# A two-layer network on one core: statistics moved by four steps, VectorE's small operations put together, gathers issued in pairs, and set-up and end rearranged

## The chip, the cores and the metric

The kernel runs on one core of one Trainium2 chip. The metric is the device time of one launch in microseconds (us), as the median of several runs. TensorE (PE in the profile), VectorE (DVE), ScalarE (ACT), GpSimd (POOL) and SyncE (SP) run each its own list of instructions and wait for one another through semaphores. Nothing but these lists and waits sets the order.

## The reference, cut to what matters

The input x has 16 images of 512 channels and 64 x 64 pixels, float32. Two layers follow one another, each added to its own input:

```python
x = x + layer0(gn(x), negative_dict)       # gn: mean and variance of 16 channels x 4096 pixels
x = x + layer1(gn(x), w_dw, w_pw, ...)
# layer0, per pixel f of 512 channels: sim = f/|f| . d/|d| for 512 rows d
#   f if the best (1 - sim)/2 is not under 0.625, else the dictionary row with the best sim
# layer1: sign(x) -> 3x3 depthwise convolution with sign(w_dw) -> batch norm
#         -> sign -> 1x1 convolution with sign(w_pw) -> batch norm
```

## The kernel before, in words

An image is 8 blocks of 512 pixels (`BLOCKS` = 128 in all), a block is 4 tiles t of 128 pixels, and the channels are 4 chunks k of 128. The program is one list of `TOTAL` = 544 steps, 32 for each image and 32 more; step = 4 g + t, and s is the step within its image. Every engine runs its own share of a step in the order written in its loop, so a late engine delays the others only through a wait. `X` holds two images in two slots.

Layer 0 of block g, tile t. ScalarE makes the normalised chunk (`norm_chunk`, L479), its float16 upper part (`high`, L486) and its squares (`square`, L493) of block g + 1. GpSimd makes the lower part (`low`, L390) and adds the squares (`add_squares`, L383). TensorE multiplies with the dictionary (`products`, L886 to L888, 12 matmuls a step) and, at t = 3, transposes the sums of squares (`norms`, L872). VectorE reduces these (`take_norm`, L699), takes the best product (`top`, L704) and its index (`where`, L709), and at the end of step t = 3 chooses the rows of the whole block (`choose`, L717 to L723). GpSimd then gathers the block's rows from a table in HBM with four indirect DMAs (`gather`, L421), all at t = 0 of the next block. At the t = 3 after that TensorE spreads the mask (`spread_kept`, L899) and transposes the rows back (`transpose_back`, L910), one chunk a step; VectorE selects (`keep`, L731) and adds (`residual`, L739).

Layer 1 of an image runs one image later. It has 16 units (pairs of row bands of one channel chunk), one in every second step from s = 8 on, and one in every step for the last image, whose units come when no more blocks are left. Unit i passes through `signs` (ScalarE, L514 to L518), `pack` (GpSimd, L409 to L413), `depthwise` (TensorE, 9 matmuls, L928), `round_lower` (VectorE, L746), `take_lower_off` (TensorE, one matmul, L935) and `mids` (ScalarE, L530); `add_bias` (GpSimd, L399) adds a bias to the residual in the unit's own step. Four units on, `pointwise` (TensorE, 8 matmuls each, L945) follows in pairs, and VectorE's `finish` (L755) adds each product of the step before to X. In VectorE's loop `finish` stands ahead of `round_lower`. SyncE stores the result and loads image q + 2 into the same slot.

Statistics. While image p is worked on, those of image p + 1 are measured: 32 chunks (`chunk_stats`, L636), each from a buffer x_next of two chunks that SyncE streams from HBM a second time (L308), also for image 1. They end in step `LAST_STAT` = 20. Then follows a chain of small operations, spread over steps s = 21 to 26: `group_means` (L644), `means` (TensorE, L859), `group_spread`, `group_square`, `group_second` (L651 to L660), `spreads` (L864), `group_variance` (L664), ScalarE's root (L472), and eight operations on 128 x 4 or 128 x 8 elements, `root_inverse` to `norm_scaled` (L669, L673, L677, L681, L685, L689, L694, L695). The last eight stand in steps s = 25 (t = 1) and s = 26 (t = 2), some ahead of `top` and some behind it. `MEANS_FREE` = 7 says which unit's bank the small matmuls borrow.

Set-up. SyncE loads the dictionary, w_pw, w_dw and eight small vectors under one semaphore, then image 0; ScalarE and VectorE wait for all eleven. VectorE measures image 0, makes its norm, and then the 36 diagonal weight tiles of the depthwise convolution (`diagonals`, L620), which are first used in step 32; only then does it enter the loop.

## Time and profile before

| | |
|---|---|
| median of 3 runs | 2854.07 us (2849.81 to 2857.67) |
| the profiled execution | 2860.53 us, its span 2858.6 us |
| busy share of TensorE, VectorE, ScalarE, GpSimd | 93%, 85%, 76%, 77% |
| granted clock of TensorE, mean | 0.993 |

All times of rows are from the start of the span. A group's row gives busy time, mean duration and the idle time of its engine before it; a bracket in a timeline names the idle time just before the instruction and what ended it. "x9" is nine like instructions merged.

### The profile page before, as it was taken

The numbers are of one execution on the slowest core, as the hardware profiler recorded it, in microseconds if no ns is written. First come the engines' busy times: TensorE is split into PE (matmuls) and PEld (weight loads), VectorE is DVE, ScalarE is ACT, GpSimd is POOL, SyncE is SP. The second block draws the span as 40 slices with busy tenths as digits, with TensorE's granted clock in tenths as the row PEclk, the third lists the DMA queues.
The fourth block names the chain that finished last, engine by engine and source line by source line (L and its number), as shares of the span: only waits on it lengthen the run. The fifth ranks groups of instructions, "written<-read, shape, count | busy, mean of one in ns | idle before, by whom it ended". The sixth has DMA issues, their size and how long they took to land.

```text
span 2858.6 us, 44265 instructions
## 1 busy us (share of the span) xinstructions
PE 2671.5 (93%) x13695; PEld 1384.6 (48%) x13936; DVE 2438.8 (85%) x5355; ACT 2186.4 (76%) x3234; POOL 2186.9 (77%) x2189
## 2 busy tenths in 40 slices
PE   1888999999999999999999999999999999999987
PEld 0444455454545545454554545455454554555542
DVE  7897988889898888989888898888989888887754
ACT  3568787787877878788787878778787787877853
POOL 2668878787878878787787877878777887878852
PEclk9899999999999999999999999999999999999999
DMA  7433556555556565565565655655655655644333
GB/s 287 159 126 115 180 195 204 194 192 207 199 184 212 192 207 201 183 222 185 190 219 181 222 188 196 212 185 194 205 198 176 214 193 204 206 137 170 109 118 118
DMA packets 249275, 534.58 MB, mean 187 GB/s; under 512 B 22721, under 2 KB 22721, under 8 KB 249026
## 3 DMA queue, kind: packets, MB, share of 16 engines
q1 hardware_dynamic: 208082, 397.50, 39.1%
q0 software_dynamic: 40960, 134.25, 15.7%
q8 instruction: 113, 1.85, 0.3%
q14 instruction: 120, 0.98, 0.1%
HBM read 397.45 MB, written 135.27 MB: 186 GB/s over the span
## 4 chain that ended last, share of the span: by engine, by line
PE 67%; DVE 18%; issue 5%; POOL 4%; DMA 4%; ACT 2%; SPq 0%; DVEq 0%; POOLq 0%; ACTq 0%
PE dwp L928 13%; PE pwp L945 13%; PE sim L886 11%; PE sim L888 11%; PE sim L887 11%; PE back L910 6%; DMA x_next<-in_x 3%; DVE bn L636 2%; DVE quot L673 2%; DVE back L731 2%; DVE X L739 2%; DVE X L755 2%; DVE tops L704 2%; PE misc L872 1%; POOL rows L421 1%
## 5 line engine op out<-in xcount | busy, mean ns | idle before, releaser
L421 POOL DMA_INDIRECT rows<-table,row_at x512 | 492.4, 962 | 415.3 <-DVE row_at L723 288.6
L886 PE MATMUL sim<-dT_hi,g_hi 128*128 128x512 f16 x2048 | 780.6, 381 | 18.8 <-DVE top_at L709 10.8
L887 PE MATMUL sim<-dT_lo,g_hi 128*128 128x512 f16 x2048 | 780.0, 381 | 0.0
L888 PE MATMUL sim<-dT_hi,g_lo 128*128 128x512 f16 x2048 | 779.7, 381 | 0.0
L493 ACT ACTIVATE sq_ring<-X,aff_q 128x512 f32<-128x512 f32 x512 | 411.8, 805 | 466.5 <-POOL sq_sum L383 466.5
L390 POOL TENSOR_TENSOR g_lo<-g_ring,g_hi 128x512 f16<-128x512 f32 x512 | 593.2, 1159 | 118.3 <-ACT g_hi L486 115.3
L928 PE MATMUL dwp<-plane,diag 128*128 128x512 bf16 x2304 | 547.4, 382 | 17.5 <-POOL plane L413 10.8
L704 DVE MAX8 tops<-sim 128x8 f32<-128x512 f32 x512 | 356.6, 696 | 214.7 <-PE sim L888 212.9
L945 PE MATMUL pwp<-mid,pw 128*128 128x512 fp8e4 x2048 | 483.7, 379 | 14.8 <-DVE lower L746 2.6
L500 ACT ACTIVATE g_sel<-X,aff 128x512 f32<-128x512 f32 x512 | 411.3, 803 | 46.3 <-DVE back L731 46.3
L486 ACT ACTIVATE g_hi<-X,aff_g 128x512 f16<-128x512 f32 x512 | 410.0, 801 | 10.0 <-PE sim L888 10.0
L479 ACT ACTIVATE g_ring<-X,aff_g 128x512 f32<-128x512 f32 x512 | 411.3, 803 | 2.8 <-DVE aff_q L695 1.6
L755 DVE SCALAR_TENSOR_TENSOR X<-pwp,bn_i,X 128x512 f32<-128x512 f32 x512 | 359.4, 739 | 50.1 <-PE pwp L945 47.6
L731 DVE COPY_PREDICATED back<-misc,g_sel 128x512 f32<-128x512 int32 x512 | 351.1, 686 | 25.8 <-PE back L910 18.0
L636 DVE BATCH_NORM_STATS2 bn<-x_next 128x6 f32<-128x512 f32 x480 | 329.2, 687 | 37.8 <-DMA x_next<-in_x 36.9
L709 DVE FIND_INDEX8 top_at<-tops,sim 128x8 uint32<-128x512 f32 x512 | 353.1, 690 | 0.0
L413 POOL TENSOR_TENSOR plane<-halves 128x512 bf16<-128x512 bf16 (+2 forms) x256 | 296.3, 1158 | 67.9 <-ACT halves L518 57.6
L739 DVE SCALAR_TENSOR_TENSOR X<-back,X 128x512 f32<-128x512 f32 x512 | 343.8, 671 | 0.2
L518 ACT ACTIVATE halves<-X,neg_mean 128x512 bf16<-128x512 f32 (+5 forms) x512 | 338.3, 709 | 0.0
L910 PE MATMUL back<-ident,rows 128*128 128x128 f32 x2048 | 311.5, 275 | 28.4 <-DVE X L739 28.1
L928 PEld LDWEIGHTS dwp<-plane,diag 128*128 128x128 fp8e4 x2304 | 223.3, 97 | 235.3 <-POOL plane L413 13.6
L383 POOL TENSOR_TENSOR sq_sum<-sq_sum,sq_ring 128x512 f32<-128x512 f32 x256 | 324.4, 1267 | 4.8 <-ACT sq_ring L493 4.7
(93 smaller groups left out, 2969.1 us busy)
## 6 DMA issues: line engine op xcount, KB each, us to landing
x_next<-in_x SPq DMA_DIRECT2D x480, 256.0 KB, 5.6
X<-in_x SPq DMA_DIRECT2D x96, 1024.0 KB, 6.8
out<-X SPq DMA_DIRECT2D x96, 1024.0 KB, 6.1
X<-in_x SPq DMA_DIRECT2D x64, 512.0 KB, 5.8
out<-X SPq DMA_DIRECT2D x64, 512.0 KB, 3.2
rows<-table,row_at POOLq DMA_INDIRECT x512, 5.6
rows<-in_L_conv_negative_dict SPq DMA_DIRECT2D x1, 1024.0 KB, 6.0
X<-in_L_conv_w_pw SPq DMA_DIRECT2D x1, 1024.0 KB, 7.7
```

Source lines behind the costliest of these rows:

```text
L390: pool.tensor_tensor(g_lo[:, g % 2, k], g_ring[:, k % 2], g_hi[:, g % 2, k], ALU.subtract).then_inc(lo_ok, 1)
L421: pool.indirect_dma_start(rows[:, g % 2, t, :], None, table[:, :], bass.IndirectOffsetOnAxis(row_at[:, g % 2, t:t + 1], 0)).then_inc(gathe ...
L479: a.activation(g_ring[:, k % 2], X[:, slot(g), k, px(b)], ACT.Identity, bias=aff_g[:, slot(g), 1, k:k + 1], scale=aff_g[:, slot(g), 0, k:k ...
L493: a.activation(sq_ring[:, k % 2], X[:, slot(g), k, block_px(g)], ACT.Square, bias=aff_q[:, slot(g), 1, k:k + 1], scale=aff_q[:, slot(g), 0 ...
L704: v.max(tops[:, g % 2, t], sim[t % 2][:]).then_inc(top_ok, 1)
L755: v.scalar_tensor_tensor(xv, pwp[m % 2][:], bn_i[:, 1, n:n + 1], xv, ALU.mult, ALU.add).then_inc(out_ok, 1)
L886: t_.matmul(sim[t % 2][:], g_h, dT_hi[:, k], start=(k == 0), stop=False)
L887: t_.matmul(sim[t % 2][:], g_h, dT_lo[:, k], start=False, stop=False)
L888: last = t_.matmul(sim[t % 2][:], g_l, dT_hi[:, k], start=False, stop=(k == KC - 1))
L910: last = t_.transpose(back[:, t * P:(t + 1) * P], rows[:, g % 2, t, k * P:(k + 1) * P], ident[:])
L928: last = t_.matmul(dwp[i % 2][:], diag[:, k, tap], plane[:, k, dy:dy + ROWS, dx:dx + W], start=(tap == 0), stop=(tap == 8))
L945: last = t_.matmul(pwp[m % 2][:], pw[:, k, n * P:(n + 1) * P], mid[:, u % 2, k, m // KC], start=(k == 0), stop=(k == KC - 1))
```

## The change

VectorE: `round_lower` stands ahead of `finish`. The eight small operations stand together in step s = 23 (t = 3), behind `residual` and ahead of `choose`; `group_square` and `group_second` stand behind `residual` in step 19. The statistics end in step 16 in place of 20, and the variance has a step more; the second small matmul takes the other bank. The diagonals go to ScalarE, ahead of its wait for the variance of image 0. Twelve of image 1's 32 chunk statistics stand ahead of the loop, and all 32 read image 1 in its slot of X; the 32 streamed DMAs of that image are gone.

GpSimd: at t = 0 only tiles 0 and 1 are gathered; at t = 1 `pack` comes first, then tiles 2 and 3. `add_bias` comes two or three steps later than before, in steps t = 1 and t = 2, and in the last image in the unit's own step as before.

Set-up: SyncE's list holds two constants, the images and the dictionary's copy; w_dw, the eight vectors and the table's zero row are issued by ScalarE. Each user waits for its own semaphore. Image 1's parts are loaded as soon as image 0's have landed.

The diff, with context left out:

```diff
--- before.py
+++ after.py
@@ -68,8 +68,9 @@
 TOTAL = STEPS * (NI + 1)
-LAST_STAT = 20
-MEANS_FREE = 7
+LAST_STAT = 16
+MEANS_UNIT = 4
+EARLY_STATS = 12
 BLOCKS = NB * NI
@@ -89,6 +90,12 @@
+def bias_step(q, i):
+    step = unit_step(q, i)
+    return step + (0 if q == NI - 1 else 2 if q == NI - 2 or step % NT == 0 else 3)
 def by_step(entries):
@@ -98,6 +105,7 @@
 UNITS = by_step((unit_step(q, i), (q, i)) for q in range(NI) for i in range(CS))
+BIASES = by_step((bias_step(q, i), (q, i)) for q in range(NI) for i in range(CS))
 PRODUCTS = by_step((product_step(q, u, m), (q, u, m)) for q in range(NI) for u in range(NU)
@@ -105,11 +113,12 @@
     if p == 1:
-        return n * (LAST_STAT + 1) // (NB * KC)
+        return (n - EARLY_STATS) * (LAST_STAT + 1) // (NB * KC - EARLY_STATS)
     return STEPS * (p - 1) + LAST_STAT + 1 - NB * KC + n
-STATS = by_step((stat_step(p, n), (p, n)) for p in range(1, NI) for n in range(NB * KC))
+STATS = by_step((stat_step(p, n), (p, n)) for p in range(1, NI) for n in range(NB * KC)
+                if p > 1 or n >= EARLY_STATS)
@@ -221,7 +230,10 @@
         streamed = [sem(f"streamed{i}") for i in range(2)]
-        const_in = sem("const_in")
+        dict_in = sem("dict_in")
+        pw_in = sem("pw_in")
+        small_in = sem("small_in")
+        zero_in = sem("zero_in")
         table_in = sem("table_in")
@@ -303,7 +315,7 @@
-                if p * CS * 2 + n >= 2 * CS + 2:
+                if p > 2 or n > 1:
                     sp.wait_ge(stat_bn, p * NB * KC + n - 1)
@@ -320,24 +332,16 @@
-            sp.dma_start(dict_rows, dic.rearrange("(k n) c -> n k c", n=P)).then_inc(const_in, 16)
-            sp.dma_start(pw_raw, w_pwT.rearrange("(k c) n -> c k n", c=P)).then_inc(const_in, 16)
-            sp.dma_start(wd[:], w_dw.rearrange("(k c) o i j -> c k (o i j)", c=P)).then_inc(const_in, 16)
-            for i, v in enumerate(bn):
-                sp.dma_start(bnv[:, i, :], v).then_inc(const_in, 16)
+            sp.dma_start(dict_rows, dic.rearrange("(k n) c -> n k c", n=P)).then_inc(dict_in, 16)
+            sp.dma_start(pw_raw, w_pwT.rearrange("(k c) n -> c k n", c=P)).then_inc(pw_in, 16)
             for b in ORDER:
...
                     load(0, b, i)
             sp.dma_start(table[1:ND + 1, :], dic).then_inc(table_in, 16)
-            sp.wait_ge(zero_ok, 1)
-            sp.dma_start(table[0:1, :], zero_row).then_inc(table_in, 16)
-            stream(1, 0)
-            stream(1, 1)
-            sp.wait_ge(dve_setup, 5)
-            for n, b in enumerate(ORDER):
-                sp.wait_ge(stat_bn, KC * (n + 1))
+            sp.wait_ge(act_setup, KC + 2)
+            for b in ORDER:
                 for i in range(PARTS[b]):
+                    sp.wait_ge(loaded[b][i], 16)
                     load(1, b, i)
@@ -346,7 +350,7 @@
                 for p, n in STATS.get(step + 1, []):
-                    if p > 1 or n > 1:
+                    if p > 1:
                         stream(p, n)
@@ -413,16 +417,19 @@
-            def gather(g):
-                pool.wait_ge(pick, 4 * g + 4)
-                at_least(pool, back_ok, KC * (g - 1))
-                for t in range(NT):
+            def gather(g, tiles):
+                if tiles[0] == 0:
+                    pool.wait_ge(pick, 4 * g + 4)
+                    at_least(pool, back_ok, KC * (g - 1))
+                if g == 0:
+                    pool.wait_ge(table_in, 16)
+                for t in tiles:
                     pool.indirect_dma_start(rows[:, g % 2, t, :], None, table[:, :],
...
-            pool.wait_ge(table_in, 32)
+            pool.wait_ge(zero_in, 16)
             pool.wait_ge(pe_setup, 4)
@@ -435,17 +442,24 @@
                 if 0 < g <= BLOCKS and t == 0:
-                    gather(g - 1)
+                    gather(g - 1, (0, 1))
+                if t == 1:
+                    for q, i in UNITS.get(step + 1, []):
+                        if i:
+                            pack(q, i)
+                if 0 < g <= BLOCKS and t == 1:
+                    gather(g - 1, (2, 3))
                 if 0 < g < BLOCKS and t == 1:
...
                     low(g + 1, t)
-                for q, i in UNITS.get(step + 1, []):
-                    if i:
-                        pack(q, i)
-                for q, i in UNITS.get(step, []):
+                if t != 1:
+                    for q, i in UNITS.get(step + 1, []):
+                        if i:
+                            pack(q, i)
+                for q, i in BIASES.get(step, []):
                     add_bias(q, i)
@@ -453,11 +467,18 @@
-            act.wait_ge(const_in, 16 * 11)
+            act.dma_start(wd[:], w_dw.rearrange("(k c) o i j -> c k (o i j)", c=P)).then_inc(small_in, 16)
+            for i, value in enumerate(bn):
+                act.dma_start(bnv[:, i, :], value).then_inc(small_in, 16)
+            act.wait_ge(zero_ok, 1)
+            act.dma_start(table[0:1, :], zero_row).then_inc(zero_in, 16)
+            act.wait_ge(dict_in, 16)
             for k in range(KC):
...
                              accum_out=d_n2[:, k:k + 1]).then_inc(act_setup, 1)
+            act.wait_ge(small_in, 16 * 9)
             a.activation(wds[:], wd[:], ACT.Sign).then_inc(act_setup, 1)
+            act.wait_ge(pw_in, 16)
             a.activation(pw[:], pw_raw, ACT.Sign, saturate=False).then_inc(act_setup, 1)
@@ -466,6 +487,12 @@
                 a.activation(dT_hi[:, k], sim[k % 2][:], ACT.Copy).then_inc(act_split, 1)
+            act.wait_ge(pool_setup, 4)
+            for k in range(KC):
+                for tap in range(9):
+                    a.activation(diag[:, k, tap], ident16[:], ACT.Copy,
+                                 scale=wds[:, k, tap:tap + 1], saturate=False).then_inc(diag_ok, 1)
@@ -532,11 +559,10 @@
-            act.wait_ge(pool_setup, 4)
             act.wait_ge(dve_setup, 3)
...
             act.wait_ge(stat, STAT_STEPS)
-            act.wait_ge(table_in, 32)
+            act.wait_ge(zero_in, 16)
             for k in range(KC):
@@ -561,7 +587,7 @@
                         signs(q, i)
-                if p + 1 < NI and s == LAST_STAT + 4:
+                if p + 1 < NI and s == LAST_STAT + 5:
                     root_of_variance(p + 1)
@@ -572,7 +598,7 @@
-            dve.wait_ge(const_in, 16 * 11)
+            dve.wait_ge(small_in, 16 * 9)
             eps_in = bnv[:, 3:8:4, :]
@@ -612,27 +638,17 @@
-            def diagonals():
-                dve.wait_ge(pool_setup, 4)
-                dve.wait_ge(act_setup, KC + 1)
-                for k in range(KC):
-                    for tap in range(9):
-                        last = v.tensor_scalar(diag[:, k, tap], ident16[:], wds[:, k, tap:tap + 1], None,
-                                               ALU.mult, saturate=False)
-                last.then_inc(diag_ok, 1)
             def chunk_stats(p, n):
...
                     dve.wait_ge(stat, (p - 1) * STAT_STEPS + 1)
-                if p:
-                    dve.wait_ge(streamed[n % 2], 16 * ((p - 1) * NB * KC // 2 + n // 2 + 1))
+                if p > 1:
+                    dve.wait_ge(streamed[n % 2], 16 * ((p - 2) * NB * KC // 2 + n // 2 + 1))
                     x_n = x_next[:, n % 2]
                 else:
-                    dve.wait_ge(loaded[b][k * PARTS[b] // KC], 16)
-                    x_n = X[:, 0, k, px(b)]
+                    dve.wait_ge(loaded[b][k * PARTS[b] // KC], 16 * (p + 1))
+                    x_n = X[:, p, k, px(b)]
                 v.bn_stats(bn6[:, k, b, :], x_n).then_inc(stat_bn, 1)
@@ -661,7 +677,7 @@
                 dve.wait_ge(stat_mm, 2 * p + 2)
-                v.tensor_scalar(var[:], dwp[0][:, KC:2 * KC], GN_EPS, None, ALU.add).then_inc(stat, 1)
+                v.tensor_scalar(var[:], dwp[1][:, 0:KC], GN_EPS, None, ALU.add).then_inc(stat, 1)
@@ -784,7 +800,8 @@
             norm_scaled(0)
-            diagonals()
+            for n in range(EARLY_STATS):
+                chunk_stats(1, n)
             for step in range(TOTAL):
@@ -793,42 +810,35 @@
                     group_spread(p + 1)
-                if after == 4:
+                if after == 5:
                     group_variance(p + 1)
-                if after == 5:
-                    root_inverse(p + 1)
-                if after == 6:
-                    norm_scale(p + 1)
+                for q, i in UNITS.get(step - 1, []):
+                    round_lower(q, i)
                 for q, u, m in PRODUCTS.get(step - 1, []):
                     finish(q, u, m)
-                for q, i in UNITS.get(step - 1, []):
-                    round_lower(q, i)
-                if after == 3:
-                    group_square(p + 1)
-                if after == 5:
-                    root_quotient(p + 1)
-                if after == 6:
-                    norm_shift(p + 1)
                 if g < BLOCKS:
...
                     stream_mean(p - 1)
-                if after == 5:
-                    root_refined(p + 1)
                 if returned(step):
                     keep(*returned(step))
-                if after == 3:
-                    group_second(p + 1)
-                if after == 6:
-                    norm_scaled(p + 1)
                 if g < BLOCKS:
...
                     residual(*returned(step))
-                if after == 5:
+                if after == 3:
+                    group_square(p + 1)
+                    group_second(p + 1)
+                if after == 7:
+                    root_inverse(p + 1)
+                    root_quotient(p + 1)
+                    root_refined(p + 1)
                     root_halved(p + 1)
+                    norm_scale(p + 1)
+                    norm_shift(p + 1)
+                    norm_scaled(p + 1)
                 if g < BLOCKS and t == NT - 1:
@@ -855,13 +865,14 @@
                 pe.wait_ge(stat, p * STAT_STEPS + 1)
-                at_least(pe, mid_ok, 2 * ((p - 2) * CS + MEANS_FREE))
+                at_least(pe, mid_ok, 2 * ((p - 2) * CS + MEANS_UNIT + 1))
                 t_.matmul(dwp[0][:, 0:KC], group_mean[:], mv[:, :, 0], start=True,
...
                 pe.wait_ge(stat, p * STAT_STEPS + 3)
-                t_.matmul(dwp[0][:, KC:2 * KC], group_mean[:], spread[:], start=True,
+                at_least(pe, mid_ok, 2 * ((p - 2) * CS + MEANS_UNIT + 2))
+                t_.matmul(dwp[1][:, 0:KC], group_mean[:], spread[:], start=True,
                           stop=True).then_inc(stat_mm, 1)
@@ -921,7 +932,9 @@
                 at_least(pe, mid_ok, 2 * (q * CS + i - 1))
-                if i == MEANS_FREE + 1 and q + 2 < NI:
+                if i == MEANS_UNIT + 2 and q + 2 < NI:
+                    pe.wait_ge(stat, (q + 2) * STAT_STEPS + 2)
+                if i == MEANS_UNIT + 3 and q + 2 < NI:
                     pe.wait_ge(stat, (q + 2) * STAT_STEPS + 4)
@@ -953,7 +966,7 @@
                 if step == STEPS:
-                    pe.wait_ge(diag_ok, 1)
+                    pe.wait_ge(diag_ok, KC * 9)
                     pe.wait_ge(dve_setup, 5)
@@ -972,7 +985,7 @@
                     means(p + 1)
-                if after == 3:
+                if after == 4:
                     spreads(p + 1)
```

## Rows read from the trace of the kernel before

**Rows 1.** The page, busy time of each engine, and the chain that ended last by line

```profile
PE 2671.5 (93%) x13695; PEld 1384.6 (48%) x13936; DVE 2438.8 (85%) x5355; ACT 2186.4 (76%) x3234; POOL 2186.9 (77%) x2189
...
PE dwp L928 13%; PE pwp L945 13%; PE sim L886 11%; PE sim L888 11%; PE sim L887 11%; PE back L910 6%; DMA x_next<-in_x 3%; DVE bn L636 2%; DVE quot L673 2%; DVE back L731 2%; DVE X L739 2%; DVE X L755 2%; DVE tops L704 2%; PE misc L872 1%; POOL rows L421 1%
```

**Rows 2.** TensorE's timeline: the transposes L872 of four successive blocks; start us, us

```profile
1329.27 0.60 PE L872 MATMUL misc<-ident,sq_sum 128*128 128x128 f32 x4
...
1352.40 0.63 PE L872 MATMUL misc<-ident,sq_sum 128*128 128x128 f32 x4 [0.32 <-DVE back L731]
...
1374.76 0.60 PE L872 MATMUL misc<-ident,sq_sum 128*128 128x128 f32 x4
...
1395.35 0.60 PE L872 MATMUL misc<-ident,sq_sum 128*128 128x128 f32 x4
```

**Rows 3.** Groups of instructions by line, VectorE; busy us and mean ns, idle

```profile
L636 DVE BATCH_NORM_STATS2 bn<-x_next 128x6 f32<-128x512 f32 x480 | 329.2, 687 | 37.8 <-DMA x_next<-in_x 36.9
L673 DVE TENSOR_TENSOR quot<-var,quot 128x4 f32<-128x4 f32 x16 | 64.1, 4008 | 0.1
```

**Rows 4.** The timeline beside one such instruction, VectorE and GpSimd; start us, us

```profile
1340.28 4.49 DVE L673 TENSOR_TENSOR quot<-var,quot 128x4 f32<-128x4 f32 x1
...
1343.59 1.15 POOL L390 TENSOR_TENSOR g_lo<-g_ring,g_hi 128x512 f16<-128x512 f32 x1
```

**Rows 5.** The timeline round the choice of a block's rows, and the next use of rows

```profile
1313.13 0.16 DVE L717 SCALAR_TENSOR_TENSOR q_min<-tops 128x4 f32<-128x4 f32 x1
...
1314.02 1.01 POOL L421 DMA_INDIRECT rows<-table,row_at  x1 [1.87 <-DVE row_at L723]
...
1317.84 0.94 POOL L421 DMA_INDIRECT rows<-table,row_at  x1 [0.30 <-ACT g_hi L486]
...
1331.00 0.39 PE L899 MATMUL misc<-ident,kept 128*128 128x128 bf16 x4
```

**Rows 6.** One line's instructions, the gathers of L421; last line of the answer

```profile
DMA to landing us min/median/max: 3.3/5.6/8.7
```

**Rows 7.** The chain of waits and the timeline of the set-up; start us, us

```profile
7.09 4.26 DMA bnv<-in_L_conv_v
...
46.66 0.20 ACT L472 ACTIVATE root<-var 128x4 f32<-128x4 f32 x1 [19.91 <-DVE var L664]
...
46.97 0.18 DVE L669 RECIPROCAL quot<-root 128x4 f32<-128x4 f32 x1 [0.43 <-ACT root L472]
...
48.34 20.37 DVE L620 TENSOR_SCALAR diag<-ident,wds 128x128 fp8e4<-128x128 bf16 x36
...
51.61 0.58 PE L886 MATMUL sim<-dT_hi,g_hi 128*128 128x512 f16 x1 [5.27 <-POOL g_lo L390]
...
67.42 1.21 POOL L390 TENSOR_TENSOR g_lo<-g_ring,g_hi 128x512 f16<-128x512 f32 x1
```

**Rows 8.** Image 0: VectorE's choices of three blocks, and one piece of the chain

```profile
80.27 0.17 DVE L717 SCALAR_TENSOR_TENSOR q_min<-tops 128x4 f32<-128x4 f32 x1
...
119.62 4.37 DMA x_next<-in_x
...
188.84 0.16 DVE L717 SCALAR_TENSOR_TENSOR q_min<-tops 128x4 f32<-128x4 f32 x1
...
202.85 0.41 DVE L717 SCALAR_TENSOR_TENSOR q_min<-tops 128x4 f32<-128x4 f32 x1
```

**Rows 9.** Waits of TensorE behind the last block; us in total, times, longest

```profile
PE dwp L935 <- DVE lower L746: 14.3, 12, 1.4
```

**Rows 10.** The timeline of one step in that stretch

```profile
2837.03 1.61 DVE L755 SCALAR_TENSOR_TENSOR X<-pwp,bn_i,X 128x512 f32<-128x512 f32 x2 [3.31 <-PE pwp L945]
...
2839.30 0.39 PE L935 MATMUL dwp<-lower,minus 128*128 128x512 bf16 x1 [1.45 <-DVE lower L746]
```

**Rows 11.** The last block's gathers and the transposes that read their rows

```profile
2735.73 1.01 POOL L421 DMA_INDIRECT rows<-table,row_at  x1 [9.54 <-PE back L910]
...
2745.34 0.60 PE L910 MATMUL back<-ident,rows 128*128 128x128 f32 x4
```

## Prediction

> **What bounds the kernel now.** I began with the page. TensorE is busy 93% of the span and the chain that ended last is mostly its lines, but two entries are not: VectorE's `quot` (L673), 2% of the span, and the streamed x_next, 3% [rows 1]. About 187 us have TensorE idle, and they lie in three places.
>
> First, TensorE's own timeline tells what a block costs. From one L872 to the next it is 20.59 us in an undisturbed block and 23.13 and 22.36 us in the two blocks that hold the end of the statistics chain, 4.3 us too much [rows 2]. The groups by line name the reason: L673, 512 numbers, takes 4008 ns in the mean of 16 [rows 3], against about 0.2 us in the set-up, where all eight small operations need 46.97 to 48.34 [rows 7]. The timeline beside one shows VectorE held for 4.49 us, to 1344.77, just when a GpSimd instruction ends at 1344.74 [rows 4]. So VectorE waits for GpSimd's stretch of unbroken work.
>
> Second, the set-up and image 0. The diagonals hold VectorE from 48.34 to 68.71, although TensorE began the first products at 51.61 [rows 7]. Then the blocks of image 0 run from 80.27 to 202.85, 17.5 us each, though the last of them, with no transfer to wait for, took 14.0; pieces such as 4.37 us of x_next are in the chain [rows 8].
>
> Third, the end: the waits of TensorE put 14.3 us in 12 waits on `lower` [rows 9]. Some matmul records are missing, so a few of the same waits stand at the matmul behind.
>
> **The small operations.** In the new place GpSimd has nothing to do: it sat idle for 1.87 us before the first gather at 1314.02, so since 1312.15, while `choose` began at 1313.13 [rows 5]; the eight operations begin where `choose` began, and GpSimd stays idle until `choose`, now behind them, is done. They cost VectorE 1.4 us [rows 7] in one step, and `choose`, the gathers and the next `finish` come 1.4 us later. VectorE is busy 85% [rows 1] of 5.15 us steps, so it wins some 0.7 us a step back and is level after two steps; TensorE next needs it closely in four. What is late next is thus GpSimd's gather, treated below. What is gained is the 4.3 us per image of rows 2, scaled to the mean L673 (4.0 against 4.49) 3.8 us. I keep 0.3 us back for the late `choose`: 3.5 x 14 images = 49 us. Bounds: 60 (all of 4.3), and 24 if half of it stays. `group_square` and `group_second` (0.2 us each) move to the same sort of place, at nothing; the four steps' shift leaves the statistics one per step and keeps every t, so it costs nothing either, and the bias of two or three steps later is covered by its user, a `finish` at least three steps behind.
>
> Here the Trainium skill has a rule, "SBUF — State Buffer", section "SBUF: two separate sides": VectorE with two SBUF inputs and GpSimd share a port pair as an exclusive lock, held for one instruction. The trace agrees that they exclude each other, but 4.49 us is longer than any one GpSimd instruction in these rows. By the page a busy GpSimd would cost an operation at most one instruction, 1.2 us; by the row it lasts until GpSimd pauses.
>
> **The gathers.** Today the fourth is issued 3.8 us after the first [rows 5]. Now `low` (1.2 us [rows 7]) and `pack` (one pass over as many numbers and a small copy, an estimate of 1.5) are in between, so it is issued about 2.7 us later, 1.2 us later in image 0, which has no `pack`. It would land at 1317.84 + 5.6 = 1323.4, with TensorE's need at 1331.0, so 7.6 us are free and 4.9 remain, 3.5 where `choose` is also late; the longest landing is 3.1 above the median [rows 5, 6]. So this costs nothing in the steady part. GpSimd's step t = 1 gets longer by two gathers and t = 0 shorter by the same; the sum of a block is unchanged, and so is the place of the third addition of squares, seven operations behind `choose`, give or take one. The exception is the last block, where steps are short: its fourth gather is issued at 2735.73 + 5.5 = 2741.2, lands at 2746.8, and the transposes that began at 2745.34 wait 1.4 us [rows 11]. Loss 1.4.
>
> **Set-up and image 0.** Eleven constants were issued by 7.09 and the last landed at 11.35 [rows 7]. Now ScalarE issues ten DMAs itself, in at most 6.5 us by the same rate, and can begin on the dictionary before the small ones are in. The gain lies between 0 and 3.4 us, since the small ones now compete with image 0; I take 2. The diagonals go to ScalarE, which was idle 19.91 us there [rows 7]: 36 operations at VectorE's 0.57 us are 20.4 us, at worst 0.5 too many, so they are hidden; without that cover they would cost their 20 us again. VectorE instead does twelve statistics at 0.69 us [rows 3], 8.2 us, from 46.3 to 54.6, and is ready about when the first sim is. The next limit is GpSimd, which ends the lower parts of block 1 at 68.6 [rows 7], now 66.6. Block 1's products follow at once and its choice some 15 us later, at 81.5. Six blocks to the eighth choice, at 14.0 plus 0.4 for 0.7 statistics more in a block (20 in 17 steps against one a step) plus 0.3 of slack, are 88.2; with 1.4 for the small operations and 1 for a port that is less surely free, the eighth choice falls at 172.1 in place of 202.85: 30.7 us. The waits for x_next are gone with the 32 transfers, 8 MB; SyncE's queue is shorter by them. Bounds: 39 (blocks of 14.0, 3.4 in the set-up) and 17 (blocks of 16.9). The first blocks of image 1 I leave as they are, plus or minus 3.
>
> **The end.** In a step with products VectorE today does two `finish`, which need the products that TensorE ends last, and then `lower`; TensorE waits 1.44 us for it [rows 10]. With `lower` first, it needs only the convolution, which TensorE does ahead of the products, and runs beside them. By the step lists thirteen steps (521, 522 and 526 to 536) have a `lower` behind `finish`: 13 x 1.44 = 18.7 us. `finish` now ends 0.7 us later, but its next user stands behind nine matmuls of the next convolution. In the steps without products nothing is gained. Bounds: 21 and 12.
>
> **Sum.** 30.7 + 49 + 18.7 - 1.4 = 97 us off the profiled execution's 2860.5, which gives 2763.5. That execution stands 6.5 us above the median, so the median falls to 2757. TensorE would be busy 96.7% of its span, which is not too much.
>
> **The rivals.**
> The stall comes back at another place: GpSimd, after its new order, still works when the eight operations come, or VectorE does not catch up and holds TensorE at t = 0 or 1. For it: GpSimd had only 1.0 us of lead before `choose` [rows 5], and six of the eight operations could wait 1.2 us each. Against: it finishes while VectorE's residual of the same step still runs. Half the gain is lost, 24 + 4: 2785.
> Image 0 keeps close to today's pace, because GpSimd's chain from choice to choice sets it and not the transfers. For it: in the last of its blocks L717 took 0.41 us, so GpSimd was no longer ahead [rows 8]. 30.7 falls to 17: 2771.
> The end's step is set by another engine than I think, as ScalarE's two `mids` and two signs; 18.7 falls to about 3: 2773. Against: neither is busy over 77% in the whole [rows 1], and the end leaves out their work for layer 0.
> Slower: the second pair of gathers, behind `pack`, makes TensorE wait at every block's L899. It decides once the fourth lands later than TensorE's need, that is from 4.9 us beyond the expected; at 1 us over that in 119 blocks it costs 119 against 97 gained: 2876. Only the longest landings come near [rows 6].
> The change does not do what it says: the operations of the new place are run beside GpSimd's work all the same, and the waits for x_next are hidden anyway. Then the end alone is left with some of the set-up, still over 0.3%.
>
> **How the numbers follow.** The forecast has 0.62, the returning stall 0.15, image 0's pace 0.12, the end 0.05, a change that does little 0.03, slower 0.03. The range goes from all upper bounds less a little, 39 + 60 + 21 = 120, taken as 2738, to the first two rivals together with a few us of the third, 2796. A measurement of this kernel tells 0.3%, 8.6 us, from no change. Within it are only the cases in which two gains fail and a new wait eats the third, 0.02; slower 0.03; faster 0.95.
>
> **What would show it.** L673 at about 0.2 us and the L872 distance at 20.6 us in every block of images 1 to 14; first MAX8 at about 55 us; eighth choice near 172 us; no x_next before image 2's; in the last steps no wait of L935 and a step 1.4 us shorter; L899 without a wait for a landing. I am wrong if VectorE's small operations are still over 1 us, if L872 distances stay over 22 us, or if TensorE waits for rows in ordinary blocks.

## The result, and the profile after

The kernel with the change takes 2749.76 us (median of 4 runs, 2748.91 to 2751.97), the kernel before 2852.91 us beside it: ratio 0.9636, 95% interval 0.9620 to 0.9651. The forecast was 2757, a fall of 97 us; the medians fell by 103.2 and the spans of the two profiled executions by 108.4 us, 2858.59 to 2750.14. The profiled execution before stands 7.6 us above its median and the one after 2.2, so 5.4 of the 108.4 us are spread between executions, and no row says in which stretch. Marked by VectorE's choices (the instruction at L733, before at L717) the 108.4 us lie here:

| stretch | forecast | measured |
|---|---|---|
| start to the eighth choice (set-up, image 0) | 30.7 | 32.9 |
| to the 16th (image 1) | 3.5 | 5.3 |
| to the 120th (images 2 to 14) | 45.5 | 54.3 |
| to the 128th (image 15) | 0 | 0.4 |
| to the end | 17.3 | 15.5 |

The page of the changed kernel, busy time and chain by line, answers to [rows 1]:

```profile
PE 2663.2 (97%) x13936; PEld 1383.9 (50%) x13936; DVE 2374.1 (86%) x5319; ACT 2193.1 (80%) x3270; POOL 2202.4 (80%) x2189
...
PE dwp L941 17%; PE pwp L958 15%; PE sim L897 13%; PE sim L899 13%; PE sim L898 13%; PE back L921 7%; PE dwp L948 2%; PE misc L883 2%; DVE bn L652 2%; DVE back L747 1%; DVE X L755 1%; PE misc L910 1%; DVE tops L720 1%; DMA x_next<-in_x 1%; DVE top_at L725 1%
```

TensorE is busy 97%, as forecast. `quot` has left the chain and x_next is down to 1% from 3%. Two groups by line of VectorE (busy us and mean ns, idle), the first of which answers to [rows 3]:

```profile
L689 DVE TENSOR_TENSOR quot<-var,quot 128x4 f32<-128x4 f32 x16 | 2.6, 163 | 0.5
L733 DVE SCALAR_TENSOR_TENSOR q_min<-tops 128x4 f32<-128x4 f32 x128 | 54.3, 424 | 0.0
```

`quot` fell from 4008 to 163 ns. The first operation of `choose` rose from 215 to 424 ns in the mean. TensorE's transposes of two blocks of image 5 answer to [rows 2]:

```profile
877.23 0.60 PE L883 MATMUL misc<-ident,sq_sum 128*128 128x128 f32 x4
...
897.81 0.60 PE L883 MATMUL misc<-ident,sq_sum 128*128 128x128 f32 x4
```

They are 20.58 us apart, as in an undisturbed block. Images 2 to 14 now have nearly the same eight blocks, 20.58, 20.72, 20.58, 21.12, 20.72, 20.59, 20.58 and 20.59: 165.5 us against 169.25 in an ordinary image before. The timeline of GpSimd and VectorE where image 5's eight operations stand, which answers to [rows 4, 5]:

```profile
942.75 1.16 POOL L417 TENSOR_TENSOR plane<-halves 128x512 bf16<-128x512 bf16 x1
944.24 0.17 DVE L685 RECIPROCAL quot<-root 128x4 f32<-128x4 f32 x1
944.45 0.16 DVE L689 TENSOR_TENSOR quot<-var,quot 128x4 f32<-128x4 f32 x1
...
945.60 0.16 DVE L733 SCALAR_TENSOR_TENSOR q_min<-tops 128x4 f32<-128x4 f32 x1
...
946.50 1.01 POOL L428 DMA_INDIRECT rows<-table,row_at  x1 [2.59 <-DVE row_at L739]
```

GpSimd's `pack` ended at 943.91, 0.33 us ahead of the first of the eight, and GpSimd then waits 2.59 us for the choice. They take 0.16 us each. The new place is free, but only just. In other blocks, the third and fourth of an image above all, `choose` itself meets a `pack` that runs still and takes up to 1.2 us, to its end. That is where most of L733's mean comes from.

The set-up, from the timeline, answers to [rows 7]:

```profile
5.62 0.47 ACTq L472 DMA_DIRECT2D bnv<-in_L_conv_v  x1
...
13.80 0.23 ACT L480 ACTIVATE wds<-wd 128x36 f32<-128x36 f32 x1 [3.24 <-DMA bnv<-in_L_conv_v]
...
17.15 0.20 ACT L484 ACTIVATE d_r<-d_n 128x4 f32<-128x4 f32 x1
...
26.63 10.61 ACT L494 ACTIVATE diag<-ident,wds 128x128 fp8e4<-128x128 bf16 x36
...
48.29 7.21 DVE L652 BATCH_NORM_STATS2 bn<-X 128x6 f32<-128x512 f32 x12
...
56.58 0.70 DVE L720 MAX8 tops<-sim 128x8 f32<-128x512 f32 x1 [1.08 <-PE sim L899]
```

The diagonals are on ScalarE while VectorE measures, and take 10.61 us there in place of the forecast 20.4. The norm is made at 48.29, against 48.34 before: nothing was gained up to there. The twelve early statistics take VectorE 7.21 us (8.2 were forecast), and the first MAX8 stands at 56.58 in place of 68.63. The choices by the same marks as [rows 8]:

```profile
66.32 0.68 DVE L733 SCALAR_TENSOR_TENSOR q_min<-tops 128x4 f32<-128x4 f32 x1
...
169.91 0.38 DVE L733 SCALAR_TENSOR_TENSOR q_min<-tops 128x4 f32<-128x4 f32 x1
```

The eighth choice was forecast at 172.1. The end, TensorE's and GpSimd's timeline behind the last choice, answers to [rows 10, 11]:

```profile
2642.76 1.01 POOL L428 DMA_INDIRECT rows<-table,row_at  x1 [8.96 <-PE back L921]
...
2649.19 0.95 POOL L428 DMA_INDIRECT rows<-table,row_at  x1 [0.30 <-issue]
...
2654.77 1.11 PE L921 MATMUL back<-ident,rows 128*128 128x128 f32 x4 [4.62 <-DMA rows<-table,row_at]
...
2704.25 0.38 PE L948 MATMUL dwp<-lower,minus 128*128 128x512 bf16 x1
...
2708.16 0.38 PE L948 MATMUL dwp<-lower,minus 128*128 128x512 bf16 x1
```

A step is 3.91 us there and L948 waits for nothing in the steps shown (3.1 us in 5 waits in the whole end, before 14.3 in 12); before it was 5.52 us, 1.44 of it wait. But TensorE stood 4.62 us at L921 for the rows of the last block.

### The profile page after: what moved, and what is told of

Read it like the earlier page. It is cut to its first block, busy times and chain, and to the rows that moved or that the text cites. A ratio compares the mean times of both kernels' runs of the same rounds, so it can differ in the third digit from the quotient of the medians.

```text
span 2750.1 us, 44488 instructions
## 1 busy us (share of the span) xinstructions
PE 2663.2 (97%) x13936; PEld 1383.9 (50%) x13936; DVE 2374.1 (86%) x5319; ACT 2193.1 (80%) x3270; POOL 2202.4 (80%) x2189
## 4 chain that ended last, share of the span: by engine, by line
PE 83%; DVE 8%; ACT 3%; issue 2%; POOL 2%; DMA 1%; ACTq 0%; SPq 0%; DVEq 0%; POOLq 0%
PE dwp L941 17%; PE pwp L958 15%; PE sim L897 13%; PE sim L899 13%; PE sim L898 13%; PE back L921 7%; PE dwp L948 2%; PE misc L883 2%; DVE bn L652 2%; DVE back L747 1%; DVE X L755 1%; PE misc L910 1%; DVE tops L720 1%; DMA x_next<-in_x 1%; DVE top_at L725 1%
## 5 line engine op out<-in xcount | busy, mean ns | idle before, releaser
L520 ACT ACTIVATE sq_ring<-X,aff_q 128x512 f32<-128x512 f32 x512 | 412.1, 805 | 450.1 <-POOL sq_sum L387 450.1
L387 POOL TENSOR_TENSOR sq_sum<-sq_sum,sq_ring 128x512 f32<-128x512 f32 x256 | 325.4, 1271 | 7.1 <-ACT sq_ring L520 4.7
L652 DVE BATCH_NORM_STATS2 bn<-x_next 128x6 f32<-128x512 f32 x448 | 307.9, 687 | 25.0 <-DMA x_next<-in_x 23.6
L897 PEld LDWEIGHTS sim<-dT_hi,g_hi 128*128 128x128 f16 x2048 | 202.6, 99 | 243.7 <-issue 19.0
```

The source lines that it names most:

```text
L520: a.activation(sq_ring[:, k % 2], X[:, slot(g), k, block_px(g)], ACT.Square, bias=aff_q[:, slot(g), 1, k:k + 1], scale=aff_q[:, slot(g), 0 ...
L897: t_.matmul(sim[t % 2][:], g_h, dT_hi[:, k], start=(k == 0), stop=False)
```

## The experiments

Experiment 2 is the kernel before with one edit, 7 builds on the kernel of 4, 11 on the second kernel of 6, and each of the others is the changed kernel with one edit. They ran on three chips, on which the kernel before had medians of 2853.6, 2854.0 and 2855.5 us, beside 2852.91 in the result above. So what is said against the changed kernel (2749.76 us) goes across chips, and is sure to about 3 us, and differences that small rest on the lengths of blocks and stretches in the profiles; the ratio is each kernel's to the kernel before on its own chip.

**1. The eight small operations beside GpSimd's work.**

```diff
-                if after == 7:
+                if after == 9:
                     root_inverse(p + 1)
```

> The changed kernel with the eight small operations still together and behind the residual, but two steps later, in step 25 (t = 1), where GpSimd has work. Theory (their price is GpSimd's unbroken work, not their number or how they are spread): the operation with two SBUF inputs (L689) takes over 2 us again in the mean, the two blocks of the statistics' end lose 3 to 4.5 us an image, 14 images give 40 to 60 us: about 2800. Rival (what helped is that they stand together, or that the statistics end four steps earlier): L689 stays near 0.16 us and the time at 2750.

Measured: 2856.32 us, ratio 1.0009 (1.0000 to 1.0019): some 106 us more, twice what was expected; this one place holds as much as the whole change brought. The group of L689, then one of its instances in the timeline with GpSimd beside it:

```profile
L689 DVE TENSOR_TENSOR quot<-var,quot 128x4 f32<-128x4 f32 x16 | 92.5, 5782 | 0.5
```

```profile
988.34 1.17 POOL L394 TENSOR_TENSOR g_lo<-g_ring,g_hi 128x512 f16<-128x512 f32 x1
989.13 6.15 DVE L689 TENSOR_TENSOR quot<-var,quot 128x4 f32<-128x4 f32 x1
989.47 1.13 POOL L403 TENSOR_SCALAR X<-X,bn_b 128x1024 f32<-128x1024 f32 x1
990.56 1.27 POOL L387 TENSOR_TENSOR sq_sum<-sq_ring 128x512 f32<-128x512 f32 x1
991.78 1.15 POOL L394 TENSOR_TENSOR g_lo<-g_ring,g_hi 128x512 f16<-128x512 f32 x1
992.92 1.11 POOL L403 TENSOR_SCALAR X<-X,bn_b 128x1024 f32<-128x1024 f32 x1
994.00 1.25 POOL L387 TENSOR_TENSOR sq_sum<-sq_sum,sq_ring 128x512 f32<-128x512 f32 x1
```

L689 was held from 989.13 to 995.28 through six GpSimd instructions without a pause, and ended when the last of them did (994.00 + 1.25). The next ones took 0.16 to 0.18 us each, as GpSimd now had nothing to do until 996.22. TensorE paid at the norms of the same block, by its waits:

```profile
PE misc L883 <- DVE back L747: 73.0, 15, 6.1
```

The two blocks of an image that pay for it take 25.3 and 22.05 us in place of 20.59 and 20.58, and in some images up to 2 us more together. By the marks of the choices that is 6.1 us up to the eighth choice, 7.1 in image 1 and 89.6 in images 2 to 14.

These waits are not the whole price. About when such a wait ends, TensorE's granted clock falls to the 1.2 GHz level for some microseconds. In image 5 the wait of L883 ends at 999.62 (PEclk is the last column but two; 0.5 is the 1.2 GHz level):

```profile
985.00:999.00 14.00, 10.02 (x50) 4.88 (x49) 12.56 (x20) 7.64 (x11) 12.49 (x12) 1.00 0.61 220
999.20:1002.60 3.40, 2.98 (x9) 1.61 (x10) 3.33 (x8) 2.23 (x3) 0.00 (x0) 0.51 0.05 18
```

The mean granted clock of the whole run is 0.985, that of the changed kernel 0.998. By an estimate from these two means that is some 85 us at half clock against 10, worth up to 37 us. So the 106 us are the price of the waits with that of the clock behind them, and the wait itself was longer than in the kernel before, L689 5782 ns against 4008; the expected 40 to 60 us counted neither. No run holds the clock fixed, so the two are not told apart.

**2. The small operations together, alone.** The kernel before, with the seven calls that make the eight operations in one place behind `residual` in step 27, and all else as before. The lines that take them out of their old places are left out here.

```diff
...
+                if after == 7:
+                    root_inverse(p + 1)
+                    root_quotient(p + 1)
...
+                    norm_scaled(p + 1)
```

> The kernel before with only one edit: the eight small operations together behind the residual of step 27 (t = 3), statistics ending in step 20 as before. Theory (the place alone gives the gain of the images 1 to 14, 3.8 us each, and 3 to 5 in image 0): L673 at 0.16 us, 55 to 62 us less than before, about 2795. Rival (the gain needs the new order of GpSimd too): less than 35 us, over 2818.

Measured: 2800.45 us, ratio 0.9817 (0.9801 to 0.9834), 53.6 us less. Its group:

```profile
L673 DVE TENSOR_TENSOR quot<-var,quot 128x4 f32<-128x4 f32 x16 | 2.6, 163 | 0.5
```

So the place alone carries about half of the gain, without the shift of the statistics and without the new order of GpSimd. The 53.6 us are not the term of 49 us alone, though: that term was images 1 to 14, which by the marks of the profiled executions are 52.2 us shorter (5.3 in image 1, 46.9 in images 2 to 14). Another 10.2 us lie ahead of the eighth choice, which stands at 192.60 in place of 202.85; the block of image 0 behind the end of the statistics took 22.22 us before and takes 16.14. The spans differ by 62.5 us where the medians differ by 53.6, as the profiled execution before was a slow one among its like.

**3. `add_bias` in the unit's own step.**

```diff
-                for q, i in BIASES.get(step, []):
+                for q, i in UNITS.get(step, []):
```

> The changed kernel with add_bias in the unit's own step again (t = 0 and 2). Theory (GpSimd does the same work in a block, and the bias has a late user): within 0.3% of 2750. Rival (the bias moves are what lets GpSimd be idle when the small operations come, or they take load off a step that needs it): L689 over 1 us, or blocks over 20.6 us, 10 us or more.

Measured: 2771.82 us, ratio 0.9712 (0.9696 to 0.9728), 22 us more. The prediction costed this part at nothing; the rival of the expectation was right. The same place of image 5 in the timeline:

```profile
951.34 1.16 POOL L394 TENSOR_TENSOR g_lo<-g_ring,g_hi 128x512 f16<-128x512 f32 x1 [1.43 <-ACT g_hi L513]
...
952.82 1.16 POOL L417 TENSOR_TENSOR plane<-halves 128x512 bf16<-128x512 bf16 x1
952.99 1.00 DVE L689 TENSOR_TENSOR quot<-var,quot 128x4 f32<-128x4 f32 x1
```

`low` waits 1.43 us for ScalarE's upper part, 1.02 in the changed kernel, and `pack` ends at 953.98, now behind the start of the operations: L689 is held until then, 1.00 us. How ScalarE comes to be late, by the order in the timeline: in its old place, t = 0, the bias stands ahead of the next `pack`, the second pair of gathers and the addition of squares (L387) behind them, and ScalarE's next square waits for that addition. Its waits of this kind grew from 450.1 to 491.6 us in the whole. The means over the run tell the same:

```profile
L739 DVE SCALAR_TENSOR_TENSOR row_at<-top_at,taken 128x4 uint32<-128x4 uint32 x128 | 55.7, 435 | 0.0
L689 DVE TENSOR_TENSOR quot<-var,quot 128x4 f32<-128x4 f32 x16 | 13.5, 845 | 0.5
```

They were 154 and 163 ns. L689 took 1.0 us in 13 of the 15 images that have it; `row_at` up to 1.1 in two or three blocks of an image. The fourth block of an image takes 21.6 to 22.2 us in place of 21.12 and the sixth 21.28 in place of 20.59: 166.7 to 167.3 us an image, 17.8 us in images 2 to 14, and 2.8 in image 1. TensorE's own waits for `lower` at L948 are 17.6 us in 36, where the changed kernel has 5.8 in 17. With the gathers in pairs, the move of the bias is what keeps GpSimd free at the place where the small operations now stand.

**4. All four gathers at t = 0.**

```diff
-                    gather(g - 1, (0, 1))
-                if t == 1:
-                    for q, i in UNITS.get(step + 1, []):
-                        if i:
-                            pack(q, i)
-                if 0 < g <= BLOCKS and t == 1:
-                    gather(g - 1, (2, 3))
+                    gather(g - 1, (0, 1, 2, 3))
```

`pack` stands at the end of the step again.

> The changed kernel with a block's four gathers again all at t = 0 and pack at the end of every odd step. Theory (gathers in pairs cost and give nothing in the steady part, but the last block's second pair lands late): ordinary blocks stay at 20.59 us, TensorE's 4.6 us wait for rows at the end is gone, about 2746. Rival (the pairs let x_next and the rows land sooner, 4.5 us in place of 5.6, and so took away the scattered waits for x_next): the landings rise to 5.6 us, scattered blocks of 21.5 to 22 us come back, 5 to 8 us: about 2753.

Measured: 2742.73 us (2742.28 to 2744.82), ratio 0.9614 (0.9598 to 0.9630), 7 us less; no run of it is as slow as the fastest of the changed kernel. The pairs cost more than they bring. By the blocks: image 1 is 3.0 us shorter (one block of 23.58 us is gone), an ordinary image 0.4 shorter (the fourth block 20.73 in place of 21.12), and the end 3.3 shorter. The rival of the expectation is there too, but smaller: x_next lands 5.7 us behind its issue in place of 4.5 (medians), and single longer blocks are back, such as image 2's, which is 1.6 us longer. They add up to 4.2 us in images 2 to 14, against 1.7 in the changed kernel, in one profile of each.

**5. The last block's four gathers at once, the others in pairs.**

```diff
-                    gather(g - 1, (0, 1))
+                    gather(g - 1, (0, 1, 2, 3) if g == BLOCKS else (0, 1))
...
-                if 0 < g <= BLOCKS and t == 1:
+                if 0 < g < BLOCKS and t == 1 and g < BLOCKS:
```

> The changed kernel with one exception: the very last block's four gathers are issued together at t = 0, ahead of pack. Theory (the pairs' price is 3.3 us at the end, where the second pair lands late, and 0.4 us in one block of each image): from the last choice to the end 105.5 us in place of 108.8, no wait of TensorE for rows: about 2746.5. Rival (the end's loss comes from elsewhere, as TensorE's lower clock there): 2749 to 2750.

Measured: 2746.55 us, ratio 0.9620 (0.9607 to 0.9633), 3.2 us less; from the last choice to the end 104.2 us in place of 108.8. The fourth gather is issued at 2646.00; the transposes of the rows, from the timeline:

```profile
2651.89 0.61 PE L921 MATMUL back<-ident,rows 128*128 128x128 f32 x4
```

The wait of 4.62 us is gone.

**6. The statistics as late as before.**

```diff
-LAST_STAT = 16
-MEANS_UNIT = 4
+LAST_STAT = 20
+MEANS_UNIT = 6
```

> The changed kernel with LAST_STAT back at 20 and the borrowed banks two units later: the small operations are in step 27 (also t = 3), one step before ScalarE needs their result. Theory A (the place against GpSimd is all that matters, ScalarE has idle time to wait): within 0.3% of 2750. Theory B (the shift by four steps is needed, since ScalarE then waits for VectorE at the end of step 27 and its chunks for the next image come late): 1 to 4 us for each of 15 images, 2765 to 2805.

Measured: 2746.35 us (2745.93 to 2746.74), ratio 0.9626 (0.9609 to 0.9642), 3.4 us less. The shift of four steps is not needed for the new place of the operations, and an ordinary image is 0.4 us shorter without it. With the four gathers at t = 0 as well:

> Four gathers at t = 0 together with the statistics ending in step 20. Each alone took 7 and 3.4 us off the changed kernel. Theory (both take away the same 0.4 us in the block of the statistics' end, and 3.3 us at the end are the gathers' own): images of 165.1 us, no better than four gathers alone, 2741 to 2743. Rival (the two are independent): 2739.5 or below.

Measured: 2742.61 us, ratio 0.9604 (0.9591 to 0.9617), the same as with the gathers alone, and an ordinary image again 165.10 us. The two parts lose the same 0.4 us of an image; taking out either wins it. The changed kernel's timeline shows how, in the fourth block of image 5:

```profile
902.39 1.03 DVE L733 SCALAR_TENSOR_TENSOR q_min<-tops 128x4 f32<-128x4 f32 x1
...
908.90 1.06 DVE L660 BATCH_NORM_AGGREGATE mv<-bn 128x2 f32<-128x48 f32 x4
...
910.57 0.39 PE L948 MATMUL dwp<-lower,minus 128*128 128x512 bf16 x1 [0.23 <-DVE lower L762]
```

VectorE is late from a `choose` that `pack` held, and then `group_means` (L660), which the shift put into this step, stands ahead of `lower` (909.88), for which TensorE waits. With four gathers this `choose` takes 0.16 us; with the statistics as late as before `group_means` is elsewhere. The changed kernel has 17 waits at L948 for `lower`, 5.8 us; this experiment has 4 (2.7 us) and experiment 4 has 5 (3.0 us), so 12 or 13 fewer, about one for each of images 2 to 14.

**7. The bias in its own step with four gathers at t = 0**, the two edits above together.

> Four gathers at t = 0 and add_bias in the unit's own step: GpSimd's order is that of the kernel before, all else is the changed kernel. With gathers in pairs the bias in its own step cost 22 us. Theory (at t = 0 it stands ahead of the addition of squares that ScalarE waits for, whatever the gathers' order, so GpSimd is late at t = 3 and VectorE's choice waits for its port): 8 us or more over 2742.7. Rival (only together with the pairs is there too much ahead of it): under 4 us.

Measured: 2757.10 us (2754.42 to 2763.00), ratio 0.9658 (0.9645 to 0.9671), 14.4 us above the four gathers alone. The number is the theory's, but the reason is not that of experiment 3. One of its waits of TensorE:

```profile
PE dwp L934 <- POOL plane L417: 17.1, 25, 2.6
```

VectorE's small operation is not held here (L682 takes 167 ns in the mean); TensorE waits for `pack`, which in GpSimd's order stands behind the four gathers. With the four gathers alone the same wait is 8.3 us in 5, so it makes 8.8 of the 14.4 us; where the rest lies was not traced. So the early bias costs in either order of the gathers, by another wait in each.

**8. The diagonals back on VectorE.**

```diff
-            for k in range(KC):
-                for tap in range(9):
-                    a.activation(diag[:, k, tap], ident16[:], ACT.Copy,
-                                 scale=wds[:, k, tap:tap + 1], saturate=False).then_inc(diag_ok, 1)
...
+            for k in range(KC):
+                for tap in range(9):
+                    v.tensor_scalar(diag[:, k, tap], ident16[:], wds[:, k, tap:tap + 1], None,
+                                    ALU.mult, saturate=False).then_inc(diag_ok, 1)
             for n in range(EARLY_STATS):
```

> The changed kernel with the 36 diagonals on VectorE again, ahead of the twelve early statistics. Theory (the diagonals hold the start of the loop and nothing gives their time back): VectorE's first top at 77 us in place of 56.6, and the eighth choice near 187 in place of 169.9, since ScalarE and GpSimd run two blocks' inputs ahead meanwhile and image 0 then goes at VectorE's pace: 15 to 20 us more, about 2767. Rival (GpSimd's chain, which ends block 1's lower parts at about 69 us either way, sets image 0): 8 us or less, 2758.

Measured: 2768.60 us, ratio 0.9702 (0.9686 to 0.9718), 18.8 us more. VectorE's timeline, diagonals and first MAX8:

```profile
48.11 20.38 DVE L803 TENSOR_SCALAR diag<-ident,wds 128x128 fp8e4<-128x128 bf16 x36
...
75.53 0.67 DVE L716 MAX8 tops<-sim 128x8 f32<-128x512 f32 x1
```

The 20.38 us move the first MAX8 by 18.95 and the eighth choice by 18.6, to 188.53.

**9. Image 1 measured from the stream**, no statistics ahead of the loop.

```diff
-EARLY_STATS = 12
+EARLY_STATS = 0
...
                 for p, n in STATS.get(step + 1, []):
-                    if p > 1:
+                    if p > 1 or n > 1:
                         stream(p, n)
...
```

The lines left out put the waits for the stream's DMAs back to what they were.

> The changed kernel with image 1's statistics streamed from HBM a second time as before, none ahead of the loop (32 in 17 steps); the diagonals stay on ScalarE. Theory (the round trips of the two-chunk buffer held VectorE in image 0): blocks of image 0 at 17 us or more up to the fifth, the eighth choice 12 to 20 us later: about 2766. Rival (GpSimd sets image 0's pace, the transfers hide behind it): under 6 us.

Measured: 2764.46 us, ratio 0.9690 (0.9674 to 0.9706), 14.7 us more; the eighth choice at 184.0. VectorE's waits from 50 to 190 us:

```profile
DVE bn L654 <- DMA x_next<-in_x: 10.3, 14, 1.5
```

The second to fourth blocks of image 0 take 20.34, 19.23 and 16.86 us in place of 14.90, 14.58 and 15.08.

**10. `finish` ahead of `round_lower`**, as before.

```diff
-                for q, i in UNITS.get(step - 1, []):
-                    round_lower(q, i)
                 for q, u, m in PRODUCTS.get(step - 1, []):
                     finish(q, u, m)
+                for q, i in UNITS.get(step - 1, []):
+                    round_lower(q, i)
```

> The changed kernel with finish ahead of round_lower again, which differs only in steps that have both, the end. Theory: TensorE waits 1.44 us again in thirteen steps, 18 to 19 us: about 2769. Rival (another engine sets the step there, and part of the wait only moved): less than 12 us, 2762 or below.

Measured: 2771.79 us, ratio 0.9712 (0.9695 to 0.9728), 22 us more, and 129.3 us from the last choice to the end in place of 108.8. Its waits there:

```profile
PE dwp L948 <- DVE lower L762: 14.3, 12, 1.4
PE dwp L941 <- DVE lower L762: 6.7, 4, 1.7
```

The first is the row of before to the tenth [rows 9]; the second, 6.7 us, is the same wait at the next matmul, where L948 has no record.

**11. The set-up's other operations out of the way of the first statistics.** On the kernel with four gathers and `LAST_STAT` = 20: ScalarE takes the root of the dictionary ahead of the signs, and the constants of the batch norms, which wait for the small vectors, are made amid image 0's statistics.

```diff
+            act.wait_ge(act_setup, KC)
+            a.activation(d_r[:], d_n2[:], ACT.Sqrt).then_inc(act_roots, 1)
             act.wait_ge(small_in, 16 * 9)
             a.activation(wds[:], wd[:], ACT.Sign).then_inc(act_setup, 1)
...
+                if n == 2 * KC:
+                    dve.wait_ge(small_in, 16 * 9)
...
+                if n == 5 * KC:
+                    dve.wait_ge(act_roots, 2)
```

> The kernel of e10 with the set-up's chain cut: ScalarE takes the dictionary's root ahead of the signs, VectorE's batch-norm constants stand inside the statistics of image 0, so that neither waits for the small vectors (landed at 13.8 us) first. Theory (my 2 us for the set-up were missed because that chain still waited for the small vectors): the statistics start near 16 us in place of 21.3, the first top near 52 in place of 56, 3 to 5 us less than e10. Rival (image 0's landing sets the statistics' end, or GpSimd takes it back): under 1 us.

Measured: 2738.82 us (2737.76 to 2741.82), ratio 0.9593 (0.9580 to 0.9606), 3.8 us less than its base on the same chip (2740.70 to 2743.05), and 11 less than the changed kernel: the fastest of all. From its timeline:

```profile
12.03 0.21 ACT L473 ACTIVATE d_r<-d_n 128x4 f32<-128x4 f32 x1
...
14.68 1.28 DVE L629 BATCH_NORM_STATS2 bn<-X 128x6 f32<-128x512 f32 x2
...
44.06 7.21 DVE L629 BATCH_NORM_STATS2 bn<-X 128x6 f32<-128x512 f32 x12
...
52.36 0.70 DVE L697 MAX8 tops<-sim 128x8 f32<-128x512 f32 x1 [1.08 <-PE sim L894]
```

The dictionary's root comes 5.1 us sooner, ahead of the small vectors' landing, image 0's statistics begin at 14.68 in place of 21.28, and the first MAX8 at 52.36 in place of 56.58. This is where the set-up's gain was to be had.

## Why the prediction was right, and where its steps missed

**The mechanism held.** The small operations were held by GpSimd's unbroken work, the new place has none, and TensorE's block fell to 20.6 us. Moving them alone wins 53.6 us (experiment 2) and moving them into GpSimd's work loses 106, with the clock's part in it (experiment 1). In experiment 1 they stand together too, so it is the place that counts and not that they are together. The 0.3 us an image kept back for the late `choose` was not lost in that place: without the shift or the pairs an image falls to 165.10 us, 4.15 under 169.25, so nearly all of the 4.3 of [rows 2]. Scaling it by the mean of L673 made the term too small: the 4008 ns hold the set-up's instance of 0.16 us, and the other fifteen come to 4.26 us, which would have given 4.1 us an image. 54.3 us in thirteen images are 3.75 each and another 5.5 us of single long blocks that are gone. These stood in changing blocks of some images (such as 21.89, 22.04 and 21.52 us). Experiment 2 still has such blocks, so the small operations' move did not remove them all; which part of the change did was not tested.

**Image 0 and set-up: the sum came right, in part by luck.** The two causes named are real: the diagonals are worth 18.6 us and image 1 measured from X 14.1 up to the eighth choice (experiments 8 and 9). But the small operations are worth 6.1 us there too (experiment 1), or 10.2 alone (experiment 2). Together that is more than the 32.9 found, so the parts overlap and are not terms that add. The prediction counted the small operations only as a loss in image 0 (1.4 and 1 us) and named no gain; their stall stood in the one block of 22.22 us. By taking the pace of the last block, 14.0 us, for all of them it took this gain in without seeing it. Block 1's choice was forecast at 81.5 and stands at 80.82, and the six blocks from there to the eighth choice took 89.1 us where 90.6 were forecast. The 2 us for the constants were 0.05: ScalarE issued the last vector at 5.62, earlier than SyncE's 7.09, but it landed at 13.80, later than 11.35 [rows 7], and the dictionary's root stood behind it. The term lay within its bounds, at their lower end. Experiment 11 shows what held it: with the root ahead of the small vectors and their constants amid the statistics, the norm is ready 4.2 us sooner.

**The end.** Thirteen steps at 1.44 us was the right wait. The step fell by 1.61 us, 5.52 to 3.91, and undoing the order costs 20.5 us there (experiment 10), near the upper bound of 21. The last block's second pair cost 4.6 us, not 1.4: its fourth gather was issued 6.4 us behind the first, not 5.5, as a bias and a `pack` stand between the pairs, and TensorE wanted the rows 7.4 us behind the first gather, not 9.6 as in [rows 11], because the shorter steps that the change makes come there too. 0.9 and 2.2 us are the miss of 3.2; experiment 5 takes the wait out. That the term of the end, with this loss, still came out near its forecast (15.5 against 17.3) is two misses against each other.

**Three parts costed at nothing were not nothing.** "The bias of two or three steps later is covered by its user" is true of its user, but the step left out what the bias had delayed in its old place: the addition of squares behind it, and through it ScalarE, `low` and `pack` up to the choice. It carries 22 us of the result (experiment 3; 14 with four gathers at once, experiment 7), and the prediction's own first rival, GpSimd still working when the operations come, is what one gets without it. "So this costs nothing in the steady part", said of the gathers in pairs, missed about 7 us with the end's in it (experiment 4), and that the shift of the statistics "costs nothing either" missed 3.4 (experiment 6), not in addition: neither sentence asked what the two do together to the `lower` of the fourth block. The rival on the slower side did not happen: in ordinary blocks TensorE never waits for rows, though the fourth gather is later.

**The range** was added up wrongly at its slow end: the first two rivals together are 28 and 13.7 us over 2757, so 2798.7, above the 2796 that was to hold a few us of the third besides. The result does not come near it.

What stays open: how much of the gain is the clock's (below), and what removed the single long blocks.

## What to carry to other kernels

An operation of 0.16 us that costs 4 to 6 is nearly all wait, so what helps is to put it where the other engine pauses; so first read what makes that pause, and keep it. Cost a move by what stood behind the instruction in its old place, not only by its user in the new one: the bias, costed at nothing, carried a fifth of the gain. And of a transfer split in two for the steady state, look at the last block by itself, where the steps are shorter.

## What was not expected of the hardware

The wait of VectorE lasts longer than any instruction of the other engine: 6.15 us through six back-to-back GpSimd instructions of 1.11 to 1.27 us, but 1.00 us, to the end of the one that ran, where GpSimd paused behind it (experiment 3). The Trainium skill, "SBUF — State Buffer", section "SBUF: two separate sides", calls the pair of ports an exclusive lock that whoever starts first has for its whole instruction. The case of one instruction agrees; the six do not, and the measurement decides. They would fit a lock that goes back to GpSimd again and again while VectorE waits, which no run here shows by itself.

The granted clock. Rows of the same stretches before, after and with the diagonals on VectorE (PEclk as in experiment 1):

```profile
62.00:76.00 14.00, 5.82 (x15) 2.14 (x16) 12.46 (x19) 6.19 (x9) 6.33 (x6) 0.51 0.15 52
90.00:280.00 190.00, 160.74 (x805) 83.28 (x807) 163.67 (x384) 140.84 (x204) 139.15 (x127) 0.93 0.40 126
```

```profile
62.00:76.00 14.00, 12.05 (x58) 5.38 (x56) 12.59 (x26) 8.87 (x14) 12.48 (x12) 1.00 0.24 65
2653.00:2660.00 7.00, 5.23 (x16) 2.73 (x17) 2.39 (x5) 2.60 (x4) 1.66 (x4) 0.51 0.01 2
```

```profile
62.00:76.00 14.00, 0.00 (x0) 0.00 (x0) 14.00 (x21) 5.96 (x9) 6.15 (x5) 0.57 0.00 1
```

Before, TensorE had half the clock in the 14 us from 62 on, with 5.82 us of work in them; from 59.33 on it waited 10.8 us for VectorE, which made the diagonals. It had half the clock again for some 27 of the 190 us from 90 on (an estimate from the mean, 0.93). After, it had full clock there (1.00 in both stretches), and half only behind the wait of 4.62 us in the last block. With the diagonals back on VectorE TensorE has no work at all from 62 to 76 us and the half clock is back there (0.57) and in the 14 us behind (0.82); from 90 on it is 1.00. The prediction counted none of this. In images 2 to 14 both kernels have 1.00, so next to nothing of the 54.3 us is the clock's. In image 1 it was 0.98 before and 1.00 after, by an estimate some 6 us at half clock, so at most 3 of the 5.3 us are from it. Experiment 2 has 1.00 there too, and the same image 1 as the changed kernel, 153.55 us against 153.53. No experiment holds the clock fixed, so its share is not shown.

Two landings. A gather lands 4.4 us behind its issue in pairs (median of the 256 landings that the profile has) and 5.6 in fours [rows 6], with no gain in time by itself, since the rows are not awaited in ordinary blocks. And a small vector, issued by ScalarE at 5.62 beside the loads of image 0, took 8.2 us to land, where the one issued at 7.09 by SyncE ahead of them took 4.26 [rows 7].
